# FFN products of batches 2 to 5 taken into the first front, shared clamps and a reordered first front

**Profile.** The page is one execution under the profiler, slowest core; times in us unless marked ns, Lnnn a source line. Parts: engine busy times, 40 slices in busy tenths (PEclk is TensorE's granted clock), DMA queues, the critical chain, the costliest instruction groups (busy, mean ns, idle before and its releaser), DMA issues. The chain is left out here.

```text
span 485.1 us, 5980 instructions
## 1 busy us (share of the span) xinstructions
PE 453.3 (93%) x2030; PEld 354.0 (73%) x2030; DVE 379.3 (78%) x795; ACT 249.9 (52%) x406; POOL 170.5 (35%) x135
## 2 busy tenths in 40 slices
PE   8879779899989999899989999899989998999996
PEld 8657665588658885688648885688648884778885
DVE  4897977779978798869977898969977897958123
ACT  1037256754667165824676164924676275826500
POOL 1625331526261345125261345125261345014010
PEclk9989899999999999999999999999999999999999
DMA  6940010002001010012001110010001000010001
GB/s 221 388 152 2 0 43 1 0 2 86 2 0 44 24 64 0 1 44 88 0 0 45 45 44 0 0 45 0 1 0 43 2 1 1 0 44 1 23 22 44
DMA packets 15952, 18.49 MB, mean 38 GB/s; under 512 B 1066, under 2 KB 13618, under 8 KB 15922
## 3 DMA queue, kind: packets, MB, share of 16 engines
q1 hardware_dynamic: 14522, 17.05, 9.9%
q10 hardware_dynamic: 1400, 1.07, 0.8%
HBM read 13.92 MB, written 4.19 MB: 37 GB/s over the span
## 5 line engine op out<-in xcount | busy, mean ns | idle before, releaser
L362 PE MATMUL pair<-wcv_sb,kk 128*128 128x256 f32 x512 | 114.3, 379 | 0.0
L362 PEld LDWEIGHTS pair<-wcv_sb,kk 128*128 128x128 f32 x512 | 96.7, 190 | 12.8
L340 PE MATMUL pair<-xck_hi,wck_hi 128*128 128x512 f32 x128 | 56.4, 440 | 12.7 <-ACT kk L515 11.9
L474 ACT ACTIVATE h<-pair,vec 128x512 f32<-128x512 f32 x16 | 11.6, 775 | 92.5 <-PE pair L262 92.5
L979 POOL TENSOR_SCALAR work<-work,decay 128x512 f32<-128x512 f32 x16 | 33.7, 2104 | 52.7 <-DVE work L724 52.7
L344 PE MATMUL pair<-xck_lo,wck_hi 128*128 128x512 f32 x128 | 50.3, 393 | 0.0
L341 PE MATMUL pair<-xck_hi,wck_lo 128*128 128x512 f32 x128 | 50.1, 391 | 0.0
L515 ACT ACTIVATE kk<-pair 128x512 f32<-128x512 f32 x64 | 37.9, 592 | 15.0 <-PE pair L344 13.4
L958 POOL TENSOR_TENSOR x<-x,bias_bc 128x1024 f32<-128x1024 f32 x8 | 18.8, 2356 | 70.1 <-DVE rwkv L771 70.1
L340 PEld LDWEIGHTS pair<-xck_hi,wck_hi 128*128 128x128 f32 x128 | 24.1, 188 | 21.8 <-ACT kk L515 15.3
L519 ACT ACTIVATE kk<-kk 128x512 f32<-128x512 f32 x64 | 38.9, 635 | 0.8
(11 more groups left out here) (113 smaller groups left out, 907.5 us busy)
## 6 DMA issues: line engine op xcount, KB each, us to landing
xt<-in_xt_dram SPq DMA_DIRECT2D x8, 512.0 KB, 3.8
x<-in_x_dram SPq DMA_DIRECT2D x8, 512.0 KB, 4.9
out_dram<-xs SPq DMA_DIRECT2D x16, 256.0 KB, 2.1
work<-in_ffn_w_dram ACTq DMA_DIRECT2D x4, 256.0 KB, 4.0
work<-in_ffn_w_dram SPq DMA_DIRECT2D x4, 256.0 KB, 4.2
kk<-in_wck_dram SPq DMA_DIRECT2D x1, 1024.0 KB, 9.2
wcv_sb<-in_wcv_dram SPq DMA_DIRECT2D x1, 1024.0 KB, 10.7
wk_sb<-in_wk_dram SPq DMA_DIRECT2D x1, 256.0 KB, 7.5
```

The costliest lines, as they stand in the source:

```text
L340: nc.tensor.matmul(key_bank(n), wck_hi[:, h, cols], xck_hi[:, h, :], start=h == 0, stop=False)
L362: last = nc.tensor.matmul(bank_of("kv", e, i)[:, t % TB * C:(t % TB + 1) * C], kk[:, n, tok:tok + P], wcv_sb[:, n, :], start=n == 0, stop= ...
```

**Timings so far.**

- time, median of 3 runs: 487.48 us (487.41 to 489.28)
- time of the profiled execution: 487.3 us
- its span: 485.1 us
- TensorE busy: 453.3 us, 93%
- VectorE busy: 379.3 us, 78%
- ScalarE busy: 249.9 us, 52%
- GpSimd busy: 170.5 us, 35%
- mean granted TensorE clock: 0.993

**Computes.**

```python
def ffn(x):        # 8 of 32 adapters, by ids, with weights w
    return einsum('k,kod,bsd->bso', w, W[ids], x) + einsum('k,ko->o', w, b[ids])

x = x + 0.5 * ffn(layernorm(x))
x = x + attn(layernorm(x))
x = x + 0.5 * ffn(layernorm(x))

def attn(x):
    h = layernorm(x) * ln1_g + ln1_b; hh = time_shift(h)      # one token back
    xk, xv, xr = (h * tm + hh * (1 - tm) for tm in (tm_k, tm_v, tm_r))
    k, v, sr = xk @ Wk.T, xv @ Wv.T, sigmoid(xr @ Wr.T)
    # wkv: a recurrence over the tokens, held in the log domain
    #   y = (e1*aa + e2*v) / (e1*bb + e2), aa and bb decayed by exp(-exp(time_decay))
    x = x + (sr * wkv(time_decay, time_first, k, v)) @ Wo.T
    h = layernorm(x) * ln2_g + ln2_b; hh = time_shift(h)
    xk, xr = (h * cm + hh * (1 - cm) for cm in (cm_k, cm_r))
    kk = square(relu(xk @ Wck.T))                             # 1024 hidden channels
    return x + sigmoid(xr @ Wcr.T) * (kk @ Wcv.T)
```

**Modification.** TensorE computes the first FFN products of batches 2 to 5 in the first front, in place of most of the warming products; ScalarE copies them from PSUM to four new tiles in SBUF (y1s), and VectorE's add_first reads them there. In the passes that lose a product, the values of token tile 2 stand ahead of the turn of the attention's norm. The clamp of the decay's exponent of channel half 0 becomes a relu on ScalarE; half 1 stays on GpSimd. The mix for r comes after the exponents, and the statistics of the next batch's x come after the second FFN's sum. In the first front the order is new on every engine, and the bias of batch 0 is added by VectorE. The diff leaves out the declarations of the semaphores and the changed count of two waits on wck_lo, which is now written in two halves.

```diff
+    EARLY = range(2, 6)
     with ExitStack() as ctx:
...
         x2b = sb("x2b", [P, NT, C])
+        y1s = {b: sb(f"y1s_{b}", [P, NT, C]) for b in EARLY}
         kinds = ("x", "x1", "xa", "x2")
...
         PAIR = {"turn_x1": 2, "turn_x2": 3, "y1": 2, "y2": 2, "k": 2, "v": 3, "r": 0, "cr": 1, "kv": 3, "o": 0, "turn_xa": 1}
-        PAIR_BUT = {("y1", 1): 1, ("turn_x2", LAST): 2, ("y2", LAST): 1}
+        PAIR_BUT = {("y1", 1): 1, ("y1", 3): 3, ("y1", 5): 3, ("turn_x2", LAST): 2, ("y2", LAST): 1}
...
             load_adapters(sp, range(0, K, 2))
-            load_xt(0)
             load_x(0)
+            load_xt(0)
             load_xt(1)
...
             load_xt(3)
+            load_xt(4)
+            load_xt(5)
             for e in range(B):
...
                 store(e - 1)
-                load_xt(e + 4)
+                load_xt(e + 6)
             store(LAST)
...
-            def to_tokens(stage, src, w, signal, b, filled, part=range(BANKS)):
+            def to_tokens(stage, src, w, signal, b, filled, part=range(BANKS), first=0):
                 for i in part:
-                    take(pair_of(stage, b), i, signal, 2 * b + i + 1)
+                    take(pair_of(stage, b), i, signal, 2 * (b - first) + i + 1)
                     for t in range(TB):
...
                 warm(3, 36)
+                pe.wait_ge(s_gate_rows, 1)
+                pe.wait_ge(s_bias_sel, 16 * K)
+                nc.tensor.matmul(pair[0][:, 0, 0:C], gate_rows[:, :], bias_sel[:, :], start=True, stop=True).then_inc(s_bias_ps, 1)
                 pe.wait_ge(s_ffn_acc, K)
...
                 last.then_inc(s_ffn_ps, 1)
-                pe.wait_ge(s_gate_rows, 1)
-                pe.wait_ge(s_bias_sel, 16 * K)
-                nc.tensor.matmul(pair[0][:, 0, 0:C], gate_rows[:, :], bias_sel[:, :], start=True, stop=True).then_inc(s_bias_ps, 1)
...
                 pe.wait_ge(xt_loaded[f % 2], 16 * (f // 2 + 1))
-                to_tokens("y1", xt_sb[f % 2], ffn_t, x1_done, f, y1_ps, part)
+                if f in EARLY:
+                    to_tokens("y1", xt_sb[f % 2], ffn_t, y1s_done, f, y1_ps, part, first=EARLY[0])
+                else:
+                    to_tokens("y1", xt_sb[f % 2], ffn_t, x1_done, f, y1_ps, part)
...
             front_r(0)
-            pe.wait_ge(q_done, 2)
-            warm(2, 45)
+            first_product(2)
+            first_product(3)
+            pe.wait_ge(thr_done, 2)
+            warm(0, 11)
             output_product(0)
-            pe.wait_ge(t1_done, 2)
-            warm(3, 14)
+            first_product(4)
             turn_xa(0)
-            warm(3, 11)
+            first_product(5)
             for e in range(B):
                 f = e + 1
-                channel_keys(e, (0, 1, 2))
+                early = (0, 1, 2) if has(e - 1) else (0, 1, 2, 3)
+                late = (5, 6, 7) if has(e - 1) else (6, 7)
+                channel_keys(e, early)
                 if has(f):
                     turn_x1(f)
-                channel_keys(e, (3,))
                 if has(e - 1):
+                    channel_keys(e, (3,))
                     turn_x2(e - 1)
-                channel_keys(e, (4,))
+                    channel_keys(e, (4,))
+                else:
+                    channel_keys(e, (4, 5))
                 if has(f):
...
                     front_v(f)
-                channel_keys(e, (5, 6, 7))
+                channel_keys(e, late)
                 if has(f):
...
                     output_product(f)
-                if has(f + 1):
+                if has(f + 1) and f + 1 not in EARLY:
                     first_product(f + 1, (0,))
                 channel_values(e, 1)
-                if has(f + 1):
+                if f + 1 in EARLY:
+                    channel_values(e, 2)
+                elif has(f + 1):
                     first_product(f + 1, (1,))
...
                     turn_xa(f)
-                channel_values(e, 2)
+                if f + 1 not in EARLY:
+                    channel_values(e, 2)
                 if e == LAST:
...
             def setup_first():
+                act.wait_ge(s_bias_ps, 1)
+                nc.scalar.activation(bias_bc[:, :], pair[0][:, 0, 0:C], ACT.Copy).then_inc(s_bias, 1)
                 act.wait_ge(s_ffn_ps, 1)
...
+            def keep_first(b):
+                for i in range(BANKS):
+                    act.wait_ge(y1_ps, 2 * b + i + 1)
+                    nc.scalar.activation(tok_bank(y1s[b], i), bank3(bank_of("y1", b, i)), ACT.Copy).then_inc(y1s_done, 1)
             def h1_of(f):
...
                 act.wait_ge(q_done, 2 * f + h + 1)
-                nc.scalar.activation(eb_v[:, h, 0:T], q[:, h, 0:T], ACT.Relu, bias=decay[:, h:h + 1]).then_inc(rect, 1)
+                last = nc.scalar.activation(eb_v[:, h, 0:T], q[:, h, 0:T], ACT.Relu, bias=decay[:, h:h + 1])
+                if h < CH - 1:
+                    last = nc.scalar.activation(eb_s[:, h, 0:T], q[:, h, 0:T], ACT.Relu, bias=growth[:, h:h + 1], scale=-1.0)
+                last.then_inc(rect, 1)
                 act.wait_ge(rect, 2 * f + h + 1)
                 nc.scalar.activation(eb_v[:, h, 0:T], eb_v[:, h, 0:T], ACT.Exp, scale=-1.0)
-                act.wait_ge(low_done, 2 * f + h + 1)
-                nc.scalar.activation(eb_s[:, h, 0:T], eb_s[:, h, 0:T], ACT.Exp).then_inc(eb_done, 1)
+                if h == CH - 1:
+                    act.wait_ge(low_done, f + 1)
+                nc.scalar.activation(eb_s[:, h, 0:T], eb_s[:, h, 0:T], ACT.Exp, scale=-1.0 if h < CH - 1 else 1.0).then_inc(eb_done, 1)
...
             residual_of(0)
+            keep_first(2)
+            keep_first(3)
+            setup_wcv()
+            keep_first(4)
             h2_of(0)
...
             past_cr(0)
-            setup_wcv()
+            keep_first(5)
             for e in range(B):
...
                 dve.wait_ge(rstd_done["x"], b + 1)
-                dve.wait_ge(xb_done, b + 1)
+                if b == 0:
+                    dve.wait_ge(xb_first, 1)
+                else:
+                    dve.wait_ge(xb_done, b)
                 for i in part:
-                    dve.wait_ge(y1_ps, 2 * b + i + 1)
+                    if b in EARLY:
+                        dve.wait_ge(y1s_done, 2 * (b - EARLY[0]) + i + 1)
+                        product = tok_bank(y1s[b], i)
+                    else:
+                        dve.wait_ge(y1_ps, 2 * b + i + 1)
+                        product = bank3(bank_of("y1", b, i))
                     for t in range(i * TB, (i + 1) * TB):
-                        last = nc.vector.scalar_tensor_tensor(tile[:, t, :], bank3(bank_of("y1", b, i))[:, t % TB, :], rstd_x[b % 2][:, t:t + 1],
+                        last = nc.vector.scalar_tensor_tensor(tile[:, t, :], product[:, t % TB, :], rstd_x[b % 2][:, t:t + 1],
                                                               tile[:, t, :], ALU.mult, ALU.add)
...
-            def stats_x1(b):
-                for t in range(NT):
-                    if t % TB == 0:
-                        dve.wait_ge(x1_done, 2 * b + t // TB + 1)
-                    last = tile_stats("x1", x1[b % X1], t)
-                last.then_inc(bn_done["x1"], 1)
-                if b > 0:
-                    dve.wait_ge(shift1_done, b)
-                aggregate("x1", b)
+            def stats_x1(b, part=range(BANKS)):
+                for i in part:
+                    dve.wait_ge(x1_done, 2 * b + i + 1)
+                    for t in range(i * TB, (i + 1) * TB):
+                        last = tile_stats("x1", x1[b % X1], t)
+                if BANKS - 1 in part:
+                    last.then_inc(bn_done["x1"], 1)
+                    if b > 0:
+                        dve.wait_ge(shift1_done, b)
+                    aggregate("x1", b)
...
                     nc.vector.tensor_tensor(xr[:, c, :], h1[:, c, 1:PAD], h1[:, c, 0:T], ALU.subtract).then_inc(d1_done, 1)
-                for m, dst, free, done in (("tm_k", xk, kp_ps, xk_done), ("tm_v", xv, vp_ps, xv_done), ("tm_r", xr, r_ps, xr_done)):
-                    for c in range(CH):
-                        dve.wait_ge(d1_done, 2 * f + c + 1)
-                        if f > 0 and c == 0:
-                            dve.wait_ge(free, 2 * f)
-                        nc.vector.scalar_tensor_tensor(dst[:, c, :], xr[:, c, :], V[m][:, c:c + 1], h1[:, c, 0:T], ALU.mult, ALU.add).then_inc(done, 1)
+                mix_with("tm_k", xk, f, kp_ps, xk_done)
+                mix_with("tm_v", xv, f, vp_ps, xv_done)
+            def mix_with(m, dst, f, free, done):
+                for c in range(CH):
+                    dve.wait_ge(d1_done, 2 * f + c + 1)
+                    if f > 0 and c == 0:
+                        dve.wait_ge(free, 2 * f)
+                    nc.vector.scalar_tensor_tensor(dst[:, c, :], xr[:, c, :], V[m][:, c:c + 1], h1[:, c, 0:T], ALU.mult, ALU.add).then_inc(done, 1)
+            def mix_r(f):
+                mix_with("tm_r", xr, f, r_ps, xr_done)
...
```

(88 more changed lines are left out.)

**Forecast.** TensorE, busy 93% of the span, was taken to set the loop's time; 13.8 (products) + 11 (waits) + 3.3 (first front) - 6 (new waits) = 22 us gave 465.4 us, range 457 to 476.

**Effect.** Faster: a run takes 3.6% less time than it did.

| | before | changed |
|---|---|---|
| time, median | 487.45 us (487.39 to 489.28, 4 runs) | 470.57 us (468.11 to 472.46, 4 runs) |
| ratio, 95% interval | | 0.9642 (0.959 to 0.9694) |
| profiled execution, time / span | 487.3 / 485.1 us | 472.46 / 470.7 us |
| TensorE busy | 453.3 us | 441.9 us |
| VectorE busy | 379.3 us | 389.2 us |

What follows compares the result with a forecast made beforehand.

Steps and rivals of the forecast that it cites:

- The waits that the clamps and the order were to remove (11 of 15.2 us): Batch loop: TensorE's waits for key product evictions (11.9 us) and xk (3.3 us); some 11 of 15.2 us would go.
- The four products (13.8 us): Batch loop: the first products of batches 2 to 5 leave TensorE's order, 3.46 us each, 13.8 us saved.
- new waits (6 us): Batch loop: TensorE comes earlier but VectorE's work stays; about 1.5 us of new waiting in four batches, 6 us given back.
- its 1.5 us: Keys of the next batch: new TensorE waiting per batch, set against coming 3.46 us earlier; xck_lo ended 228.95, keys began 229.26.
- whether VectorE follows a period some 4 us shorter: Batch loop: the point named least sure, as VectorE is 78% busy; no size of its own.
- case of 491 us: Slower kernel: idle before batch 3's product lowers front clock, kept products delay first keys, VectorE holds old periods; slower 0.02.
- The first front, 3.3 us shorter: First front: the second scan's wait and batch 1's normalisation ahead of batch 0's both go, 3.3 us saved.
- The two savings: First front: 1.92 us of the second scan's wait for the clamped exponential, and 1.38 us of batch 1's normalisation.

**Why the total was close although one term of it was worth nothing.**

The forecast was 465.4 us with a range of 457 to 476; the kernel took 470.57 us, from 487.45. The main cause of the gain is that ScalarE hardly stands still in the loop any more for GpSimd's clamp of half 1 of the exponent, since GpSimd no longer has that of half 0 to do first: with one clamp moved to ScalarE, and nothing else, the kernel before took 472.62 us (ratio 0.9675, 0.9638 to 0.9712). With VectorE's and GpSimd's new order in the loop as well it took 468.68 us (0.9579, 0.9541 to 0.9618), which is the whole gain of the change (0.9642, 0.959 to 0.9694). The products moved out of the loop brought nothing that can be seen in it.

**The waits that the clamps and the order were to remove (11 of 15.2 us): right in its way, too small in size, 17.1 us.** TensorE waited 11.9 us in all for the evictions of the key products and 3.3 us for the mix for k; in the changed kernel it is 1.1 and 0.4 us. That is 13.7 us less, and the loop got 17.1 us shorter by these two parts: 13.2 by the clamps and 3.9 by the order. In a full pass the two waits were 2.15 us (1.59 and 0.56) and the pass got 2.71 us shorter, from 54.27 to 51.56; the other 0.56 us also lie between the first keys of a pass and the product for r, in which both waits stand, and are not traced to anything. The way of it: an engine works in its own order, so a relu that TensorE needs stood behind an exponential that stood behind GpSimd's clamp. With one clamp moved, ScalarE's wait for GpSimd there fell from 1.82 to 0.16 us and the relu came 1.9 us sooner, as forecast. With both clamps put back on GpSimd the changed kernel took 493.31 us, slower than the kernel before (ratio 1.0102, 1.0057 to 1.0147): the waits for the evictions came back with 13.2 us, and the granted clock fell more often, for some 8.6 us more (an estimate, from the length of each slow stretch and its clock). The new order without the moved clamp was run in that kernel alone, where the waits for xk stayed gone and those for the evictions didn't.

**The four products (13.8 us) less new waits (6 us): wrong, they were worth nothing in the loop.** The idea that TensorE would stop more often for the keys' input was right, but its size was not. The waits are 2.2 us at the head of each of four passes, 8.8 in all and not 6. The row from which the forecast worked, the end of xck_lo 0.31 us ahead of the first key, does not give its 1.5 us (3.46 less 0.31 is 3.15), and what the first key of a pass waits for is xck_hi. The rest of the 13.8 went in three ways that the forecast didn't have. A pass of the changed kernel with a product taken out is 51.10 us, and the same pass with all products in it and TensorE busy throughout is 51.56. Of the 3.46 us taken out, 2.2 are idle time, 0.45 more go by between the first keys and the output product (34.05 us against 33.60), and some 0.35 are left by subtraction, not traced to anything; 0.46 us a pass remain. Then, behind one of these four waits, the clock fell: the granted clock was 0.61 for the next 4.2 us, and the pass that began there took 52.09 us, not 51.10. The last of the late starts falls on a pass that has its product in it again, and that took 52.04 us and not 51.55. In sum the loop is 398.4 us with the products out and 398.5 with them in.

```profile
221.00:223.70 2.70, 0.59 (x3) 1.00 0.00 0
223.79:228.00 4.21, 4.21 (x12) 0.61 0.00 0
228.00:240.00 12.00, 12.00 (x50) 1.00 0.00 0
```

These are stretches of TensorE in the changed kernel (length, busy us and instructions, granted clock, DMA). The fall of the clock agrees in kind with the Trainium skill, "TensorE: Matmul & The Clock Gate", section "Part 1: The HAM clock gate (the "warmup" mystery)", by which the gate follows how busy the array has lately been.

What holds the pass is VectorE between the output product and the keys' input. From its first sum with the output product to the mix that gives the keys' input (xck) it has no idle time but 0.2 us for the product's second half and 0.5 us for GpSimd's root, and the same work whether TensorE has a product fewer or not. In the kernel with all products in the loop TensorE came to the keys some 1.6 us later than it could have begun them (an estimate: 2.36 us behind the start of xck_hi, against 0.77 in the changed kernel). That was all that a missing product could give a pass. Of it VectorE took 0.7 back, as its leg was 13.51 us long instead of 12.82, and the later output product 0.45, which leaves the 0.46 us measured. The longer leg is GpSimd's doing: the sum of xs and thc took 2.40 us beside GpSimd's sum where it took 1.74 with the products in, and 0.69 without GpSimd beside it. With GpSimd's sum at a later place the wait for the keys' input fell from 2.2 to 0.5 us, but the sum then stretched the normalisation from 1.38 to 3.47 us, and the time stayed, 470.03 us. The forecast named this doubt, whether VectorE follows a period some 4 us shorter, and put it into its case of 491 us together with other losses, but had no term for it in the sum.

The Trainium skill, "SBUF — State Buffer", section "Who interferes with whom", says that a VectorE instruction with two inputs in SBUF contends with a GpSimd instruction that reads SBUF, and so does VectorE in a two-port mode. The trace agrees: with both operands in SBUF the add of the kept product took 1.33 us in its second half, beside a GpSimd sum, and 0.88 in its first, beside no more than a root of four elements. In the kernel before, with the product in PSUM, the halves took 0.88 and 0.86 us, and the second one stood beside a GpSimd sum as well. So the copy to SBUF opened this add to the contention.

**The first front, 3.3 us shorter: wrong, it was 3.0 us longer in the profiled execution, and no shorter without an early fall of the clock.** The two savings were there (the second scan no longer waits its 1.92 us for ScalarE, and batch 1 is normalised later), but other costs stood ahead of them. GpSimd's bias sum of batch 1, moved beside the mix for k, made that mix 3.49 us instead of 1.41. TensorE then idled 3.92 us, and the product for k ran at a granted clock of 0.58 and took 5.37 us instead of 3.67. These costs ate the savings: in the run that moved GpSimd's sum of x and xa in the loop, whose front is the changed kernel's, the first keys began at 69.31 us, and in the kernel before at 69.33. The 3.0 us up to the changed kernel's 72.35 are a fall of the clock that its profiled execution had and that one had not: the granted clock was 0.50 at 16 to 20 us, while the first products ran, and the mix for k began at 31.50 us instead of 28.46. With the bias sum put behind the clamps the kernel took 468.08 us and had its first keys at 67.57 us, 1.7 us sooner: the mix gave 2.1 us and the product for k 1.7, and most of what these two gave beyond 1.7 us was lost again where the sum now holds up the denominator (2.80 us instead of 1.28).

**The sum.** Forecast: 13.8 + 11 + 3.3 - 6 = 22 us. In the profiled execution: about 17.1 from the clamps and the order (415.8 to 398.7), 0.3 from the products (398.7 to 398.4), -3.0 from the front, 14.4 in all. Two misses of 7.5 and 6.3 us were covered in part by a term that was 6.1 too small, so the total came out nearer than its parts, which is luck. Without the early fall of the clock the front is at 0 and the sum at 17.4 us; by the medians the gain is 16.9.

**What to carry to other kernels.**

Work taken out of the busiest engine pays only until the next cycle through the other engines closes: add up that cycle from its rows (here from the output product over VectorE's order to the keys' input) before the removed time is booked, and look for a stretch in which the busiest engine would arrive earlier than its input. Look first at short waits that come back in each pass with one engine's order behind another's; here moving one operation of 2.1 us off the slow engine was worth more than 13.8 us of matmuls. And for each operation put on GpSimd, ask which VectorE operation runs beside it.

**What the runs showed of the hardware.**

- A short idle time of TensorE, in a stretch that is otherwise full, can cost clock. Behind 1.86 us of waiting the granted clock was 0.83 over the next 10 us in one pass and 1.00 in five others of the same kernel. Behind 2.2 us it was 0.59 to 0.62 over the next 4.2 us at all four heads of a pass in the kernel with both clamps on GpSimd, and at one of four in the changed kernel; behind the seven waits of 1.46 to 1.62 us of the kernel before it stayed 1.00. What decides between them is open.
- Four VectorE operations with all their large inputs in SBUF were, beside a GpSimd sum, not slowed a little but ended when the sum did or about half a microsecond later: 0.69 us became 2.40 beside a sum of 2.35, 1.38 became 3.47 beside one of 2.51, 1.41 became 3.49 beside one of 2.60, and 0.69 became 1.74. The add with its product in PSUM kept its 0.86 us beside a GpSimd sum of 1.28. Moving the GpSimd operation moved the delay with it, in both experiments that did so.
- The changed kernel varies more from one execution to the next (468.11 to 472.46 us, with a mean granted clock of 0.995 in the fastest and 0.984 in the slowest) than the one with the sum of x and xa later (469.8 to 470.15 us, clock 0.996 throughout). In the slowest, the one that was profiled, the early fall of the clock in the first front cost 3.0 us.
